# Attention and mixture-of-experts stack on one core: query and key pieces spread in two steps, half 0 of batch 0 first, and a reordered last stage

## The chip, the core and the metric

The kernel runs on one core of one Trainium2 chip. The metric is the device time of one execution in microseconds. A profile of one execution is read beside it: its engines are PE (TensorE matmul), PEld (its weight loads), DVE (VectorE), ACT (ScalarE), POOL (GpSimd) and SP (SyncE, which only issues DMAs).

## The reference, cut to what matters

```python
x = hidden_states                                   # (4, 256, 512)
x = x + attn_a(layernorm(x), Wqkv, q_ln, k_ln, Wout) # 32 heads of 16, causal, ALiBi, clip, layernorm of q and k
x = x + ffn(layernorm(x))                           # x @ W_base + b, plus a top-2-of-8 routed rank-16 product
x = x + attn_b(layernorm(x), Wq, bq, ...)           # 32 heads of 16, causal, with biases
x = x + ffn(layernorm(x))                           # the same ffn weights
```

Both attentions work on four batches of 256 rows. The second has other weights, and biases instead of clip, ALiBi and the layernorm of q and k.

## The kernel before, in words

There are eight stages: `g` = 0 to 3 are the four batches through attention A and the ffn, `g` = 4 to 7 the same batches through attention B and the ffn. A stage works on 256 rows, two tiles `t` of 128 rows. `b` in the code is the stage ahead.

Steps of a stage, by their names in the code: `x_load` (DMA of the rows to `xa`), `ln1_*` (layernorm), `xt` (transpose), `qkv(g, t, n, c)` (products for q, k, v, that is n = 0, 1, 2; four chunks c of three matmuls of 512 columns, since each float32 factor is split in a high and a low part; in stage 0 one plain float32 matmul per chunk), `qkv_out`, `qk_power`, `qk_norm` (clip and layernorm of q and k, into the tile that `normed` names), `turn` (transpose of q or k), `lift` (scale and shift), and then the split of the transposed q (u = 0) and k (u = 1) into three bfloat16 pieces: `piece_high` on ACT, `piece_rest` on DVE, `piece_mid` and `piece_low` on POOL, all in `pieces_t`. `expand(g, n, u)` is six DMAs from `pieces_t` in on-chip memory to `qt` or `kt`, for half n of the heads (16 heads); each head then has its six pairs of pieces stacked along the contraction. SP issues them; in stage 0 ACT issues those of k (`expand_k`).

Then per head `s` (two matmuls) and `s_max` (DVE, peak of each row), per eight heads `peak_pieces`, `peak_turn`, `peak_copy`, `peak_rows` (a small DMA of the peaks into `qt`), per pair of heads `st`, `exp`, `mask`, and per two pairs `pv`, `o_copy`, `o_turn`, `o_norm`. At the end `at` (transpose), `wo`, `wo_out` (adds the residual that `x2_load` brought into `x2`), `ln2_*`, `x2t`, `h` (gate and rank-16 products), `h_out`, `route_*`, `hwt` (transpose of the routed product), `ffn(g, t, c)` (chunks 0 to 3 are the base weights, chunk 4 the routed part, which needs `hwt_low`), `ffn_out`, and `y_store`.

Each engine runs one fixed list. The list comes from `order_of_work` (L251), a small planner in the kernel: `work()` gives each step its engine, an assumed length and what it must come after; the planner then picks, for each engine that is free, the ready step with the lowest rank, and `SHIFT` adds constants per kind of step to the ranks. The real waits are semaphores. `ps_mm` has two banks; a product takes one and gives it back when its output step has read it. `ps_tr` is one bank for all transposes. `ps_s` has two banks for the heads' scores.

Two details matter here. In stage 0 the tile `x2` serves as a second q and k tile for t = 1; in later stages there is one (`qf`), so a product's output at (g, 1) waits until (g, 0) has been turned:

```python
            return x2[:, u, :] if g == 0 and t else qf[:, u, :]      # L478, normed
                    if k >= 4:
                        dve.wait_ge(S["turned"], k - 1)               # L1117, qkv_out
```

And the list of `qkv` takes both tiles' q and k ahead of either tile's v.

Of the kernel before, what the change touches and what calls it, by code (L numbers as in the profile page):

```python
# [24 lines left out]
P = 128  # L25
# [32 lines left out]
PRODUCTS = ("qkv", "wo", "ffn", "h")  # L58
LOAD = dict(PE=1.5, DVE=1.5)
TRANSFER = dict(w_load=(0.8, 2.4), x_load=(1.5, 2.4), x2_load=(1.5, 2.4), y_store=(0.8, 1.8), expand=(2.6, 0.6),  # L60
                expand_k=(2.6, 0.6))
SHIFT = dict(at=(-171.6, -0.79), at_high=(-60.1, 1.29), at_low=(-8.3, 0), exp=(-145.4, -1.05), expand=(170, -1.28),
             expand_k=(-189.2, -0.91), ffn=(13.2, -0.15), ffn_out=(173.5, 0), h=(16.5, 0.57), h_out=(-72.3, -2.06),
             hwt=(-102.1, -0.22), hwt_high=(54.8, -0.64), hwt_low=(338.5, 0.32), land_expand=(-4.4, 0),
             land_expand_k=(16.9, 0), land_w_load=(12.3, 0), land_x2_load=(-3.2, 0), land_x_load=(-6.6, -0.18),
             land_y_store=(6.6, -0.17), lift=(-99.4, 1.42), ln1_norm=(332.5, -0.25), ln1_power=(190.3, -0.95),
             ln1_stats=(387.1, 0), ln2_norm=(-72.1, -0.56), ln2_power=(23.3, 0), ln2_stats=(-161.4, 0.58),
             mask=(-66.1, -1.45), o_copy=(-80.7, -0.34), o_norm=(1.1, 0.46), o_turn=(-48, -0.27),
             peak_copy=(610.6, -0.56), peak_pieces=(-63.6, -0.09), peak_rows=(21.5, 1.09),
             peak_turn=(-167.3, -0.78), piece_high=(-215.9, -0.11), piece_low=(-88.9, 0.35),  # L70
             piece_mid=(203, -0.61), piece_rest=(-194.6, 0.06), pv=(12.3, 0), qk_norm=(369.2, 0),
             qk_power=(-2.2, 0.15), qkv=(11.2, -0.9), qkv_out=(-13.7, 0), route_exp=(-368.2, 2.25),
             route_max=(-23, -2.08), route_rank=(-449.7, 0), route_weight=(-481.1, 1.61), s=(-2.7, 0.43),
             s_max=(-327.1, -0.45), small_constants=(-185, 0), st=(-16.3, 0.83), turn=(-95.9, 0.73),
             w_high=(-320.9, 0), w_load=(68.8, -0.07), w_low=(50.4, -2.4), w_low_pool=(58.7, -0.9),
             wo=(-34.2, 1.48), wo_out=(49.1, 0.7), x2_bias=(-30.7, 0), x2_load=(45.2, 0.32), x2_plus=(-84.9, 0.14),
             x2t=(-47.9, -0.71), x2t_high=(248.5, -1.65), x2t_low=(-232.6, -0.79), x_load=(45.7, 0.81),
             xt=(-79, 0.43), xt_high=(-49.3, -0.18), xt_low=(-52.6, -1.81), y_store=(-94.2, 0.64))
# [7 lines left out]
def work():  # L86
# [6 lines left out]
    def spread(g, n, u):  # L93
        return ("expand", g, n, u) if g or not u else ("expand_k", g, n)
# [9 lines left out]
    for n in range(3 * KC, N_B + KC):  # L104
        add("w_load", (n,), "SP", 0.46, ([("x_load", 1)] if n == 3 * KC else []) +
            [lows(n - STAGED)] +
            ([("qkv", 0, 1, (n - STAGED) // KC, KC - 1)] if n < 3 * KC + STAGED else []), landing=4.0)
    for n in range(N_B + KC):
# [3 lines left out]
        if n >= N_B:  # L112
# [3 lines left out]
            0.69 if on_vector(n) else 1.27, [("w_high", n)])  # L116
    add("constants_in", (0,), "queue", 2.3, [("piece_in", 3 * KC - 1)])
    add("small_constants", (0,), "DVE", 0.5, [("constants_in", 0)])
    for g in range(STAGES):
# [4 lines left out]
            [("xt", b, 1), ("y_store", g - NB, 1)] + ([("piece_in", 3 * KC - 1)] if g == 1 else []), landing=4.0)  # L124
        for t in range(NT):
# [7 lines left out]
            for n in range(3):  # L133
# [5 lines left out]
                elif a and (g or not t):  # L139
                    first.append(("turn", *last, n))  # L140
# [1234 lines left out]
```

## Time and profile before

| what | us |
|---|---|
| median of 3 runs | 525.88 (522.09 to 527.58) |
| the profiled execution, its own time | 526.57 |
| its span, first to last instruction | 524.7 |
| PE busy in the span | 474.2 (90%) |
| DVE, POOL, ACT busy | 362.3, 270.7, 265.3 |
| mean granted TensorE clock | 0.961 |

The times in the rows below are microseconds from the start of the span. The profiled execution took 1.9 us more than its span, and 0.7 us more than the median.

### The profile page before, as it was taken

How to read it: one execution, taken by the hardware profiler on the slowest of the kernel's cores; microseconds unless marked ns; L12 is line 12 of the kernel's file. 1: busy time of each engine (PE TensorE's matmuls, PEld its weight loads, DVE VectorE, ACT ScalarE, POOL GpSimd, SP SyncE). 2: the span in 40 equal slices, each digit the busy share in tenths (PEclk: the TensorE clock that was granted, in tenths of full speed). 3: DMA queues.
4: the chain of work that ended last, by engine and by line, in shares of the span. 5: the costliest groups of instructions: out<-in, count | busy, mean ns of one | idle time of the engine just before them, and what ended most of it. 6: DMA issues, size and time to landing. Idle time of an engine off the chain costs nothing.

```text
span 524.7 us, 11407 instructions
## 1 busy us (share of the span) xinstructions
PE 474.2 (90%) x3784; PEld 347.5 (66%) x3784; DVE 362.3 (69%) x1553; ACT 265.3 (51%) x490; POOL 270.7 (52%) x513
## 2 busy tenths in 40 slices
PE   3992599889999999979999989999999999999766
PEld 1451277557766776768677877788778877676455
DVE  3662677678849998876965896859576866685233
ACT  5574086737752787635534546436444643164320
POOL 4688168727641785337434375358334643463330
PEclk9997599999999999999999999999999999999778
DMA  8929821540057006470325113430433041400101
GB/s 271 171 90 262 195 81 34 151 123 3 3 142 213 11 23 205 144 196 1 96 75 166 41 50 96 132 93 11 134 98 87 25 118 57 128 3 23 62 0 41
DMA packets 42850, 50.58 MB, mean 96 GB/s; under 512 B 6140, under 2 KB 31484, under 8 KB 42748
## 3 DMA queue, kind: packets, MB, share of 16 engines
q1 hardware_dynamic: 39432, 47.89, 32.8%
q10 hardware_dynamic: 3360, 1.97, 1.7%
q8 instruction: 31, 0.51, 0.4%
q14 instruction: 27, 0.22, 0.1%
HBM read 20.08 MB, written 4.19 MB: 46 GB/s over the span
## 4 chain that ended last, share of the span: by engine, by line
PE 61%; DVE 15%; DMA 8%; POOL 6%; ACT 5%; issue 4%; ACTq 1%; POOLq 0%; DVEq 0%
PE ps_mm L638 11%; PE ps_mm L639 10%; PE ps_mm L640 10%; PE ps_pv L747 8%; DVE masked L1154 5%; PE ps_st L721 4%; PE ps_s L703 3%; DMA xa<-x 3%; PE ps_tr L645 3%; PE ps_s L702 3%; DMA qt<-nmt 2%; DMA kt<-pieces_t 2%; PE ps_pv L645 2%; PE ps_st L723 2%; PE ps_mm L791 2%
## 5 line engine op out<-in xcount | busy, mean ns | idle before, releaser
L1154 DVE CUSTOM_DVE_ANT_0 masked<-ps_s,cbf 128x128 f32<-128x128 f32 (+1 forms) x512 | 153.0, 352 | 36.4 <-PE ps_s L703 35.4
L934 ACT ACTIVATE pt<-ps_st 128x768 f32<-128x768 f32 x128 | 103.5, 809 | 65.7 <-PE ps_st L723 48.0
L1055 POOL TENSOR_SCALAR_AFFINE_SELECT pt<-pt 128x512 f32<-128x512 f32 x128 | 82.7, 647 | 104.5 <-ACT pt L934 104.2
L702 PE MATMUL ps_s<-kt,qt 109*128 109x128 bf16 x256 | 54.4, 227 | 15.2 <-DMA kt<-pieces_t 12.5
L703 PE MATMUL ps_s<-kt,qt 109*128 109x256 bf16 x256 | 63.7, 280 | 0.0
L721 PE MATMUL ps_st<-qt,kt 112*128 112x256 bf16 x256 | 57.0, 276 | 5.6 <-DMA qt<-nmt 4.2
L747 PE MATMUL ps_pv<-pt,v 128*17 128x256 f32 (+1 forms) x1024 | 54.7, 331 | 4.7 <-DVE on L1171 2.6
L723 PE MATMUL ps_st<-qt,kt 112*128 112x128 bf16 x256 | 49.0, 218 | 0.0
L638 PE MATMUL ps_mm<-wq_h,xt_h 128*128 128x512 f32 x104 | 48.1, 462 | 0.2 <-issue 0.2
L702 PEld LDWEIGHTS ps_s<-kt,qt 109*128 109x128 bf16 x256 | 24.6, 98 | 35.6 <-issue 21.4
L943 ACT ACTIVATE ot<-ps_pv 128x256 f32<-128x256 f32 x64 | 24.4, 382 | 40.0 <-PE ps_pv L747 39.7
L747 PEld LDWEIGHTS ps_pv<-pt,v 128*17 128x17 f32 x1024 | 23.9, 97 | 29.3 <-issue 9.6
L1154 DVE DVE_READ_ACCUMULATOR2_ANT pm<- 128x1 f32 x512 | 42.4, 83 | 0.0
L639 PE MATMUL ps_mm<-wq_l,xt_h 128*128 128x512 f32 x104 | 41.5, 399 | 0.0
L640 PE MATMUL ps_mm<-wq_h,xt_l 128*128 128x512 f32 x104 | 41.4, 398 | 0.0
L721 PEld LDWEIGHTS ps_st<-qt,kt 112*128 112x128 bf16 x256 | 24.8, 97 | 24.6 <-issue 17.0
L638 PE MATMUL ps_mm<-xt_h,wq_h 128*128 128x256 f32 x128 | 40.0, 313 | 0.0
L1030 POOL TENSOR_TENSOR pieces_t<-rest,pieces_t 128x512 bf16<-128x512 f32 x32 | 37.2, 1164 | 2.7
L639 PE MATMUL ps_mm<-xt_l,wq_h 128*128 128x256 f32 x128 | 36.0, 281 | 0.0
L640 PE MATMUL ps_mm<-xt_h,wq_l 128*128 128x256 f32 x128 | 36.0, 281 | 0.0
L1026 POOL CAST pieces_t<-rest 128x512 bf16<-128x512 f32 x32 | 20.3, 635 | 18.2 <-DVE rest L1136 17.1
L638 PE MATMUL ps_mm<-wb_h,at_h 128*128 128x512 f32 x64 | 29.4, 460 | 0.0
(134 smaller groups left out, 1160.0 us busy)
## 6 DMA issues: line engine op xcount, KB each, us to landing
qt<-pieces_t SPq DMA_DIRECT2D x96, 128.0 KB
kt<-pieces_t SPq DMA_DIRECT2D x84, 128.0 KB
stage<-wqkv SPq DMA_DIRECT2D x18, 256.0 KB, 3.9
xa<-x SPq DMA_DIRECT2D x4, 512.0 KB, 7.2
stage<-wout SPq DMA_DIRECT2D x8, 256.0 KB, 4.2
x<-x SPq DMA_DIRECT2D x4, 512.0 KB, 4.3
mid<-x SPq DMA_DIRECT2D x8, 256.0 KB, 2.5
xa<-mid SPq DMA_DIRECT2D x4, 512.0 KB, 4.3
```

The costliest lines, as they stand in the source:

```text
L638: pe.matmul(dst, a_h(c), b_h(c), start=start, stop=False)
L639: pe.matmul(dst, a_h(c), b_l(c), start=False, stop=False)
L640: return pe.matmul(dst, a_l(c), b_h(c), start=False, stop=stop)
L702: pe.matmul(bank[:, 0:P], qt[0:PEAK, h, 0:P], kt[0:PEAK, h, 0:P], start=True, stop=True)
L703: pe.matmul(bank[:, P:3 * P], qt[0:PEAK, h, P:2 * P], kt[0:PEAK, h, :], start=True, stop=True)\
L721: pe.matmul(bank[:, 0:3 * P].rearrange("p (b q) -> p b q", b=3)[:, 0:3:2, :], kt[0:ROWS, h, 0:P], qt[0:ROWS, h, :].rearrange("p (b q) -> p ...
L723: ins = pe.matmul(bank[:, P:2 * P], kt[0:ROWS, h, P:2 * P], qt[0:ROWS, h, P:2 * P], start=True, stop=True)
L747: ins = pe.matmul(ps_pv[32 * j:32 * j + HD + 1, cols], v[:, g % 2, part, h, :], rhs, start=part == 0, stop=part == 1, skip_group_check=Tru ...
L934: nc.scalar.activation(pt[:, p % PT_RING, :, :], ps_st[:, :].rearrange("p (e f) -> p e f", e=2)[:, :, 0:SEQ + P], ACT.Exp, scale=HD ** -0. ...
L1030: nc.gpsimd.tensor_tensor(part(pieces_t[:, u, 2, :, :], g, t), rest_of(g, u), part(pieces_t[:, u, 1, :, :], g, t), ALU.subtract)\
L1055: nc.gpsimd.affine_select(out=w, in_=w, compare_op=ALU.is_ge, fill=0.0, base=0, pattern=[[0, 4], [1, P]], channel_multiplier=-1).then_inc( ...
L1154: ins = nc.vector.tensor_tensor_reduce(masked[:, h % 2, part], bank[:, part], cbf[:, 3 * P - keys:3 * P], 1.0, -3.0e38, ALU.add, ALU.max, ...
```

## The change

1. `expand` becomes `spread_high` (the three DMAs of a set of six that copy the high piece, issued once `piece_high` is done) and `spread_low` (the three with the middle and low pieces). In stage 0 the planner lists half 0, high and low, ahead of half 1 on each issuing queue.
2. Loads that were issued around that time are listed behind the low q set of half 1 of stage 0: the three `rows` loads (now `row_load`), the loads of `wbase` and all later weights, and `x_load(2)`.
3. `x2` is the second q and k tile in stages 0 and 1, and `x2_load(0)` waits for all turns of stage 1.
4. Last stage: the residual is loaded into `xa` (as soon as `xt(7, 1)` is done) and all sums are made there; `h` writes to the two banks of `ps_s`; `ffn` no longer is listed behind `h` and `x2_plus`; in all stages the routed part of `ffn` is a step of its own, `ffn_low`. `wo` of the last stage is listed behind `at_low` and the ffn of stage 6 only, not behind the residual's load and bias.
5. The planner's `SHIFT` constants are all new and have up to four numbers a kind, and the assumed length of `s_max` is 0.61 instead of 0.56.

```diff
+            return x2[:, u, :] if g < 2 and t else qf[:, u, :]
...
-                    if k >= 4:
-                        dve.wait_ge(S["turned"], k - 1)
+                    own = k - 4 if g < 2 or (g, t) == (2, 0) else k - 2
+                    if own >= 0:
+                        dve.wait_ge(S["turned"], own + 1)
+                    if k >= 2:
+                        dve.wait_ge(S["lnq_shift"], k - 1)
...
-        add("w_load", (n,), "SP", 0.46, ([("x_load", 1)] if n == 3 * KC else []) +
+        add("w_load", (n,), "SP", 0.46, ([("x_load", 1)] if n == 3 * KC else [("spread_low", 0, 1, 0)] if n == 4 * KC else []) +
...
+    add("row_load", (0,), "SP", 1.6, [("spread_low", 0, 1, 0)])
...
-                add(*(("expand", (g, n, u), "SP") if g or not u else ("expand_k", (g, n), "ACT")), 3.9, [("piece_low", g, 1 if a else n, u), ("st", b, PAIRS * (n + 1) - 1)], landing=2.5)
+                add("spread_high" + kind, own, queue, 1.95, [("piece_high", g, 1 if a else n, u),
+                                                             ("st", b, PAIRS * (n + 1) - 1)])
+                add("spread_low" + kind, own, queue, 1.95, [("piece_low", g, 1 if a else n, u), ("spread_high" + kind, *own)])
...
+            def spread(g, n, u, low):
+
+                t = NT - 1 if g < NB else n
                 if g:
                     sp.wait_ge(S["st_done"], NP * (g - 1) + PAIRS * (n + 1))
-                heads = slice(WIDE * GH * n, WIDE * GH * (n + 1))
                 for r, piece in enumerate((PIECES_Q, PIECES_K)[u]):
+                    if (piece > 0) == low:
+                        sp.wait_ge(S[("piece_high", "piece_mid", "piece_low")[piece]], turn_no(g, t, u))
+                        sp.dma_start((qt, kt)[u][r:FENCE:SLOTS, half(n), :],
+                                     pieces_t[:, u, piece, WIDE * n:WIDE * (n + 1), :]).then_inc(S[f"qk_in{n}"], 16)
...
+            first += [("ffn_low", b, 1)] if ends else held
...
+            add("h", (g, t), "PE", 0.97, [("x2t_low", g, t), ("hwt", b), lows(N_GATE - 1)] + [("s_max", g, H - 1)] * ends,
+                take=None if ends else "products")
...
+                first = [("x2t_low", g, t), lows(N_LOW - 1)] + ([] if ends else [("x2_plus", g, t), ("h", g, 1)])
```

## Rows read from the trace of the kernel before

**Rows 1.** Page, part 2: busy tenths and clock, 40 slices of 13.1 us
```profile
PE   3992599889999999979999989999999999999766
PEclk9997599999999999999999999999999999999778
```
**Rows 2.** Waits of PE, whole span: total us, times, longest
```profile
PE ps_s L702 <- DMA kt<-pieces_t: 12.5, 1, 12.5
...
PE ps_st L721 <- DMA qt<-nmt: 4.2, 3, 2.9
```
**Rows 3.** Stretches: length; PE, PEld, DVE, ACT, POOL busy; PE clock, DMA share, GB/s
```profile
41.00:70.00 29.00, 14.86 (x69) 8.87 (x70) 13.36 (x68) 9.15 (x21) 15.22 (x26) 0.65 0.85 197
...
44.00:56.40 12.40, 0.00 (x0) 0.01 (x1) 1.55 (x3) 4.23 (x7) 7.80 (x9) 0.63 1.12 241
56.40:63.80 7.40, 5.90 (x26) 1.85 (x26) 6.67 (x42) 0.27 (x1) 0.83 (x4) 0.50 0.92 216
...
66.00:225.00 159.00, 153.37 (x1279) 109.50 (x1279) 128.35 (x546) 103.27 (x197) 91.74 (x185) 0.99 0.33 96
225.00:240.00 15.00, 11.50 (x74) 9.78 (x73) 9.59 (x45) 4.04 (x8) 6.99 (x15) 0.89 0.57 144
240.00:485.00 245.00, 239.94 (x2151) 187.05 (x2151) 177.64 (x836) 118.68 (x213) 122.81 (x236) 1.00 0.27 77
...
494.00:521.60 27.60, 22.57 (x84) 17.83 (x84) 9.76 (x26) 4.02 (x7) 5.66 (x9) 0.75 0.03 10
```
**Rows 4.** DMA totals of the stretch 39 to 57 us
```profile
DMA packets 3899, 4.69 MB, mean 260 GB/s; under 512 B 401, under 2 KB 2854, under 8 KB 3895
```
**Rows 5.** Timeline around the first spread: start, length, engine, line, out<-in, [idle before]
```profile
32.63 0.63 ACT L897 ACTIVATE pieces_t<-rest 128x512 bf16<-128x512 f32 x1
...
39.13 4.76 SPq L607 DMA_DIRECT2D qt<-pieces_t  x6
...
40.92 1.16 POOL L1030 TENSOR_TENSOR pieces_t<-rest,pieces_t 128x512 bf16<-128x512 f32 x1
...
42.11 4.03 ACTq L837 DMA_DIRECT2D kt<-pieces_t  x6
...
44.58 4.38 SPq L607 DMA_DIRECT2D qt<-pieces_t  x6
...
56.42 0.26 PE L702 MATMUL ps_s<-kt,qt 109*128 109x128 bf16 x1 [12.47 <-DMA kt<-pieces_t]
```
**Rows 6.** Timeline of PE, 60 to 69 us
```profile
60.12 0.29 PE L702 MATMUL ps_s<-kt,qt 109*128 109x128 bf16 x1 [0.18 <-DVE pm L1154]
...
61.36 0.29 PE L702 MATMUL ps_s<-kt,qt 109*128 109x128 bf16 x1 [0.18 <-DVE pm L1154]
...
64.51 0.78 PE L638 MATMUL ps_mm<-wq_h,xt_h 128*128 128x512 f32 x1
...
68.91 0.27 PE L721 MATMUL ps_st<-qt,kt 112*128 112x256 bf16 x1
```
**Rows 7.** Timeline of PE and DVE in the last stage
```profile
497.47 0.51 PE L638 MATMUL ps_mm<-wo_h,at_h 128*128 128x512 f32 x1
...
511.39 0.73 PE L638 MATMUL ps_mm<-wb_h,at_h 128*128 128x512 f32 x1
...
515.77 0.38 PE L645 MATMUL ps_tr<-ident_r,hs 128*128 128x128 f32 x2
517.08 0.50 PE L638 MATMUL ps_mm<-wl_h,hw_h 128*128 128x512 f32 x1 [0.93 <-DVE hw_l L1253]
...
517.88 0.39 PE L638 MATMUL ps_mm<-wb_h,at_h 128*128 128x512 f32 x1
...
521.16 0.40 PE L640 MATMUL ps_mm<-wl_h,hw_l 128*128 128x512 f32 x1
...
495.78 0.69 DVE L1178 TENSOR_TENSOR at_l<-ps_tr,at_h 128x512 fp32r<-128x512 f32 x1 [1.83 <-ACT at_h L949]
...
514.63 0.42 DVE L1249 TENSOR_TENSOR hs<-hs,pr 128x256 f32<-128x256 f32 x1
```

More of the change, by code:

```diff
@@ L57 @@
 TAKEN_BY = {"wo_out": "wo", "ffn_out": "ffn", "h_out": "h", "qkv_out": "qkv", "piece_rest": "qkv"}
-PRODUCTS = ("qkv", "wo", "ffn", "h")
+SINGLE = ("route_max", "route_exp", "route_rank", "route_weight", "hwt", "hwt_high", "hwt_low", "x_load", "x2_load")
+PRODUCTS = ("qkv", "wo", "ffn", "ffn_low", "h")
 LOAD = dict(PE=1.5, DVE=1.5)
[L60 to L78, printed above, removed]
@@ L138, in work @@
                     pass
-                elif a and (g or not t):
-                    first.append(("turn", *last, n))
+                elif a and g:
+                    first.append(("turn", *((g - 1, t) if g == 1 else (1, 0) if (g, t) == (2, 0) else last), n))
                 elif a:
@@ L209, in work @@
             ends = g == STAGES - 1
-            first = [("at_low", g, 0 if ends else 1), ("x2_load", g)]
+            first, held = [("at_low", g, 0 if ends else 1)], [("x2_load", g)]
             if g % NB == 0:
@@ L218, in work @@
                     take="products" if c == 0 else None)
-            add("wo_out", (g, t), "DVE", 0.69, [("wo", g, t, KC - 1)], give="products")
+            add("wo_out", (g, t), "DVE", 0.69, [("wo", g, t, KC - 1)] + held, give="products")
             add("ln2_stats", (g, t), "DVE", 0.9, [("wo_out", g, t)])
@@ L285, in order_of_work @@
     for k in steps:
-        first, apart = shift.get(k[0], (0.0, 0.0))
-        rank[k] += first + apart * (k[1] if len(k) > 2 else 0)
+        first, apart, begin, end = (*shift.get(k[0], ()), 0, 0, 0, 0)[:4]
+        rank[k] += first
+        if len(k) > 2 or k[0] in SINGLE:
+            rank[k] += apart * k[1] + (begin if k[1] == 0 else end if k[1] == STAGES - 1 else 0)
     head = {kind: 0 for kind in queue}
@@ L346, in order_of_work @@
                         needs[u] -= 1
+                        came[u] = now
     return order, now
@@ L352, in build @@
     plan, _ = order_of_work()
-    mm_units = [s[:4] if s[0] == "qkv" else s[:3] for s in plan if s[0] in ("wo", "h", "ffn", "qkv")]
+    mm_units = [s[:4] if s[0] == "qkv" else s[:3] for s in plan
+                if s[0] in ("wo", "ffn", "qkv") or s[0] == "h" and s[1] < STAGES - 1]
     mm_units = list(dict.fromkeys(mm_units))
@@ L623, in _ @@
                     .then_inc(S["extra_in"], 16)
-            for n in range(3):
-                load_rows(n)
-            does = {"x_load": x_load, "x2_load": x2_load, "y_store": y_store, "expand": expand,
+            does = {"row_load": row_load, "x_load": x_load, "x2_load": x2_load, "y_store": y_store, "spread_high": spread_high, "spread_low": spread_low,
                     "w_load": w_load}
```

164 lines of the change are left out of this document (107 added, 57 removed).

## Prediction

> **What bounds the kernel now.** I read the page's 40 slices first [rows 1]: PE is at nine tenths or more almost everywhere except in three places, the first 13 us, the slices from 39 to 66 us, and the last 40 us; in the last two the granted clock falls too. Then the stretches [rows 3]: from 66 to 225 us PE is busy 153.37 of 159.00 us, from 225 to 240 us 11.50 of 15.00, and from 240 to 485 us 239.94 of 245.00 us, at a clock of 0.99 to 1.00 in the two long ones. So for 419 us the order of work hardly matters as long as PE has something to do: 5.6 + 3.5 + 5.1 = 14.2 us of idle in all. DVE, the next engine, is busy 128.35 of 159.00 us in the first of them, so it is no bound. Hence work that PE gets done earlier is worth its length at the end, if PE finds other work later. The waits of PE say what the hole is [rows 2]: one of 12.5 us, on the DMAs that spread k into `kt`. The rest of its named waits are small beside it.
>
> The hole in the timeline [rows 5]: the high piece of q's second tile is made by ACT at 32.63 to 33.26, k's low piece by POOL at 40.92 to 42.08. SP issues q's six DMAs of half 0 at 39.13, ACT those of k at 42.11 to 46.14, SP the six of half 1 at 44.58. The first score matmul starts at 56.42, 14.3 us after k's last piece was there. The reason is traffic, not issue: from 39 to 57 us 4.69 MB move at 260 GB/s [rows 4], and the DMA share of 44 to 56.4 us is 1.12, that is full [rows 3]. Half 0 is 12 DMAs of 16 partitions x 16 heads x 256 x 2 bytes, 1.57 MB; the other 3.1 MB are half 1 and loads that nobody waits for yet, and half 0 lands with them. PE meanwhile has products that it could do (`qkv` of stage 1: tile 1's q and k, and both v's) but its list holds them back, since tile 1 needs the one q and k tile free and v is listed behind it.
>
> **Term 1, the start.** What is wasted from 41 to 70 us, the most that can come back: idle 29.00 - 14.86 = 14.1 us; 5.90 us of PE work at clock 0.50 [rows 3], which at 1.00 would take half, 2.95; and an estimated 1 for the products that follow before the clock is back. Sum 18 us.
>
> *When half 0 lands now.* The order of pieces stays: k's low piece at about 42.1, then three DMAs instead of six behind it, by the 4.03 / 6 = 0.67 us each of [rows 5] until 44.1. Six of the twelve (high) and q's low three can be gone before. If 1.57 MB alone had to pass from 39.1 at 260 GB/s, it would be 6.0 us, 45.1. If all of half 1's q (0.79 MB, which SP issues while ACT still issues k) goes in between, 9.1 us, 48.2. I take 46.5, between them and nearer the first, because the q set's high pieces can start at 33.3 when the queue is loose. So the scores begin 56.4 - 46.5 = 9.9 us earlier (8.2 to 11.3).
>
> The Trainium skill speaks against counting on strict order (DMA: Bandwidth & Descriptors, section "Issuing engines are not separate DMA queues"): transfers issued by SP and by ACT run on the same engines and interleave. Half 1's q set on SP would then mix with half 0's k set on ACT. By that rule the landing is the 48.2 above and the gain 8.2 instead of 9.9; no row here separates the two queues' packets in time.
>
> *What PE does until then.* Four units of `qkv` (1,1,q), (1,1,k), (1,0,v), (1,1,v), 12 matmuls each; a matmul at full clock follows the one before after (521.16 - 517.88) / 14 = 0.234 us [rows 7], so 11.2 us. PE ran out at 56.42 - 12.47 = 43.95 [rows 5]. From the first score to the first `st` it is 68.91 - 56.42 = 12.5 us [rows 5, 6], set by DVE (two heads per 61.36 - 60.12 = 1.24 us [rows 6], eight heads 5 us) and by the chain of peaks; that stays. So the first `st` comes at 46.5 + 12.5 = 59 us, and between 43.95 and 59 (15 us) PE has 11.2 us of products and 20 heads of scores, 384 columns or 0.17 us each at full clock (512 take 0.234), 3.5 us: nearly full, and the clock has no reason to fall. Before, its first such product started at 64.51 [rows 6], so by 68.9 it had done at most 4.4 us of this work, some at half clock, say 3 us. So at the first `st` the new kernel is 9.9 us earlier and some 8 us of PE work ahead: ceiling 18.
>
> Of the 8 us I count 3. Once the products are used up, attention of stage 0 has less beside it, and DVE, POOL and ACT must carry it faster than before: DVE is at 81% of its time from 66 to 225 us [rows 3], so where PE's load falls it can go about a fifth quicker, 26 us (66 to 92, where PE was full) shrink by some 4 to 5. POOL also gets back what it did in the hole, 7.80 us of weight splitting and pieces [rows 3], whose loads now come later; that takes 1 to 2 off. Term 1: 13 us, from 7 (landing at 48.2 and a little new idle) to 18. If the extra tile buys nothing, the 9.9 stand alone.
>
> The extra tile costs its wait: DVE now waits for `lnq_shift` of the product before, behind which `s_max` of heads is queued. POOL's chain of three small operations is 1.2 us; it has run by then in the old order, since `turned` of k - 1 implied it. I cost it at nothing, up to 1 us where DVE gets there first. `x2_load(0)` behind stage 1's turns, the row loads and `x_load(2)` behind the spread: needed by `wo_out(0)`, `x2_plus(0)` and stage 2, all some tens of us later; nothing, at most 1 us.
>
> **Term 2, the tail.** Now [rows 7]: the routed product is ready for its transpose at 514.63 + 0.42 = 515.05, but PE is in `ffn` tile 0 and takes it at 515.77: 0.7 us. Then the routed part starts at 517.08, and behind it stand tile 1's twelve base matmuls from 517.88 (2.8 us) before the last one ends at 521.56. After the change all base chunks can run before 517 (in PE's waits ahead of either `h`, and from the second `h`, behind which tile 0's start now at 511.39, to 515), so behind `hwt_low` only six matmuls are left, 6 x 0.234 + 0.17 = 1.6 us: end of PE at 518.6 instead of 521.56, 3.0 us. `wo`: its third chunk needs `at_low`, done at 495.78 + 0.69 = 496.47, and starts at 497.47; with the first two chunks in PE's holes before the last transpose, 1.0 us. Sum 4.7. The clock is the unknown: 0.75 over 494 to 521.6 us [rows 3], 22.57 us busy. More work in the gaps may lift it (up to 2 us more), an `at_low` wait inside `wo` may keep it low (the same 2 us less). I take 4.5, from 2.5 to 6.5.
>
> **Term 3, the middle.** The planner's constants are all new, so the order changes in every stage. There are 14.2 us of idle to win or to lose against; nothing in the rows says which. I count 0, from 4 less to 5 more.
>
> **Sum.** 526.57 - 13 - 4.5 = 509.1 on the profiled execution; its own time is 0.7 above the median, so 508.4 by the median, rounded to 509.
>
> **Rivals.**
> - *Only the start's shift, and the products ahead are given back.* Attention of stage 0 becomes bound by its chain (DVE, peaks, POOL with the split weights), and holes open at 60 to 110 us. Then 7 to 10 of term 1, 3 of term 2: 513 to 518, say 516. For it: POOL's and DVE's load in that stretch. Against: they are at 58% and 81%.
> - *Everything comes back:* 18 and 6: 502, perhaps 500. For it: PE had work at all times in the middle.
> - *It does not do what it says:* PE's or ACT's list puts something ahead, ACT's issue of k's DMAs stands behind a norm, or half 0 still lands with the loads, at 52 or later, and PE, filled with products for 11 us, then waits. Then 4 or less from the start, 1 to 2 from the tail, minus a few us of the middle: 522 to 527, no change.
> - *Slower.* The small DMA of peak rows: `st` waited 4.2 us for it in three places, 2.9 in the longest [rows 2]. There are 32 of them. High pieces are now spread before the rest is made, so the traffic of the next stage's spread (12 DMAs a half) moves toward the time at which a stage's own last peak rows travel, and they queue behind it. At 2.9 us each it eats the gain of 17.5 from six collisions on, of 14 boundaries of a half; at ten collisions, 29 us, it is 12 us slower, 537.
>
> **How the numbers follow.** This kernel's runs spread by about 1% (522 to 528), so faster or slower within 1% is no change. Chances: forecast (504 to 513) 0.48; shift only (513 to 520.6) 0.25; everything (below 504) 0.10; no change 0.11; slower 0.06. Range 501 to 520: it leaves out the last two and a little of the third. Faster by over 1%: 0.48 + 0.25 + 0.10 = 0.83.
>
> **What would show it.** The wait of PE on `kt<-pieces_t` falls from 12.5 us to under 3; the first `ps_s` matmul lies at 45 to 49 us and the first `ps_st` at 57 to 61; matmuls of `wq_h,xt_h` lie between 44 and 56 us; the clock in slices 4 and 5 stays near full. From 66 us on PE has no more than 14 us idle up to the last 40. At the end fewer than ten product matmuls follow `hw_l`. Wrong would be: half 0 landing after 50 us, a new hole of several us between 60 and 110 us, or waits of `ps_st` on `qt<-nmt` above 8 us in total.

## The result and the profile after

The changed kernel takes 521.26 us (median of 20 runs, 517.09 to 526.23), the kernel before 524.58 in the 20 runs beside it (521.19 to 529.98). The ratio is 0.9943 [0.9922, 0.9964]: 3.0 us less, not the 17.5 forecast, and outside the range. The profiled execution took 521.37 us, its span 518.8, its clock 0.974.

The page first: busy tenths and clock in 40 slices of 13.0 us, against [rows 1].

```profile
PE   3995877889999999899999899999999999999776
PEclk9999958999999999999999999999999999999979
```

Slices 4 and 5 (39 to 65 us) were at two and five tenths, with the clock falling; they are now at five and eight, at full clock. But seven, seven, eight and eight tenths follow in slices 6 to 9, where nine, nine, eight and eight had stood, and the low clock is in slice 6 (65 to 78 us), behind the first scores rather than ahead of them.

The stretches of the changed kernel: length; PE, PEld, DVE, ACT, POOL busy; PE clock, DMA share, GB/s.

```profile
41.00:51.50 10.50, 5.25 (x23) 3.73 (x22) 3.83 (x7) 4.42 (x7) 5.21 (x10) 1.00 1.11 243
51.50:61.00 9.50, 8.92 (x50) 6.34 (x50) 7.83 (x40) 1.34 (x2) 1.70 (x7) 1.00 0.81 226
61.00:92.00 31.00, 22.23 (x177) 12.55 (x178) 20.59 (x111) 21.26 (x46) 24.35 (x41) 0.72 0.39 113
92.00:125.00 33.00, 29.93 (x240) 20.29 (x241) 22.76 (x102) 20.47 (x37) 17.16 (x41) 0.95 0.30 86
41.00:92.00 51.00, 36.40 (x250) 22.63 (x250) 32.25 (x156) 27.02 (x55) 31.27 (x57) 0.83 0.62 161
125.00:300.00 175.00, 168.97 (x1430) 129.20 (x1432) 136.14 (x592) 97.91 (x182) 92.53 (x183) 1.00 0.34 99
300.00:480.00 180.00, 177.25 (x1606) 138.18 (x1594) 135.04 (x629) 86.56 (x157) 93.58 (x174) 1.00 0.27 78
```

And of the kernel before, in stretches that were not shown:

```profile
61.00:92.00 31.00, 30.46 (x223) 21.79 (x223) 25.15 (x124) 20.75 (x44) 21.82 (x47) 0.89 0.20 66
41.00:92.00 51.00, 36.86 (x251) 24.97 (x252) 31.36 (x154) 26.22 (x54) 32.35 (x60) 0.80 0.56 137
92.00:125.00 33.00, 28.86 (x247) 18.76 (x245) 23.55 (x113) 20.44 (x37) 17.56 (x38) 1.00 0.39 108
125.00:300.00 175.00, 168.58 (x1428) 126.15 (x1426) 138.07 (x596) 98.60 (x182) 87.61 (x177) 0.99 0.34 99
300.00:480.00 180.00, 176.37 (x1589) 138.39 (x1588) 132.18 (x616) 85.39 (x155) 95.49 (x180) 1.00 0.27 75
```

The row to compare is that of 41 to 92 us: 36.86 us busy in 251 matmuls before, 36.40 in 250 after. PE filled the wait for `kt`, and by 92 us it has done no more than before, counted in matmuls: from 61 to 92 us it idles 8.8 us, where it had idled 0.5. Idle from 41 to 92 is 14.1 us before and 14.6 after; from 92 to 480 it is 14.2 and 11.9. That agrees with where the two stand when stage 6 ends: its last `ffn_out` starts at 484.65 us before and at 482.37 after, 2.3 us earlier. From there to the end of the span it is 40.05 us before and 36.4 after, 3.6 less. Of the 5.9 us between the spans, the start and the middle gave 2.3 and the tail 3.6. These are two single profiles, and they differ by more than the timed runs do: the profiled execution of the kernel before took 2.0 us more than the median of its 20 runs, that of the changed one 0.1 more. So 5.9 stands for 3.0, and the shares of start and tail are no firmer than that.

PE's waits, against [rows 2] (total us, times, longest):

```profile
PE ps_s L753 <- DVE pm L1217: 6.4, 11, 1.7
PE ps_s L753 <- DMA kt<-pieces_t: 4.9, 3, 3.2
...
PE ps_st L772 <- DMA qt<-nmt: 0.9, 2, 0.6
```

The start, against [rows 5] and [rows 6]. From the timeline:

```profile
42.68 1.63 SPq L621 DMA_DIRECT2D row<-rows  x3
43.61 0.62 ACTq L891 DMA_DIRECT2D kt<-pieces_t  x1
44.41 2.38 SPq L616 DMA_DIRECT2D stage<-wbase  x4
44.80 1.91 ACTq L891 DMA_DIRECT2D kt<-pieces_t  x3
46.84 1.13 SPq L616 DMA_DIRECT2D stage<-wgate  x2
51.53 0.22 PE L753 MATMUL ps_s<-kt,qt 109*128 109x128 bf16 x1 [3.19 <-DMA kt<-pieces_t]
```

and from the chain, the last DMA of half 0 (start, length to its landing):

```profile
43.61 7.79 DMA kt<-pieces_t
```

Half 0 is issued by 44.2 us and lands at 51.4. Meanwhile SP, whose own queue is past q's low pieces of both halves, issues the loads that stand "behind" the spread, and ACT goes on to half 1.

### The profile page after: what moved, and what is told of

Same layout as the page of the kernel before. It is cut to its first block, busy times and chain, and to the rows that moved or that the text cites. A ratio compares the mean times of both kernels' runs of the same rounds, so it can differ in the third digit from the quotient of the medians.

```text
span 518.8 us, 11436 instructions
## 1 busy us (share of the span) xinstructions
PE 472.5 (91%) x3784; PEld 347.4 (67%) x3784; DVE 362.6 (70%) x1553; ACT 265.9 (51%) x490; POOL 271.4 (52%) x513
## 4 chain that ended last, share of the span: by engine, by line
PE 64%; DVE 12%; ACT 6%; DMA 5%; SPq 4%; POOL 4%; issue 4%; ACTq 1%; POOLq 0%
PE ps_mm L689 12%; PE ps_mm L690 10%; PE ps_mm L691 10%; PE ps_pv L798 7%; PE ps_st L772 5%; PE ps_s L754 4%; SPq L654 4%; DVE masked L1217 4%; PE ps_tr L696 3%; DMA kt<-pieces_t 3%; PE ps_s L753 2%; PE ps_mm L712 2%; PE ps_pv L696 2%; PE ps_st L774 2%; ACT rest L914 2%
## 5 line engine op out<-in xcount | busy, mean ns | idle before, releaser
L994 ACT ACTIVATE pt<-ps_st 128x768 f32<-128x768 f32 x128 | 103.7, 810 | 66.0 <-PE ps_st L774 55.9
L772 PE MATMUL ps_st<-qt,kt 112*128 112x256 bf16 x256 | 58.5, 282 | 2.8 <-ACT pt L994 1.7
L774 PE MATMUL ps_st<-qt,kt 112*128 112x128 bf16 x256 | 50.3, 223 | 0.0
L689 PE MATMUL ps_mm<-wq_h,xt_h 128*128 128x512 f32 x104 | 46.8, 450 | 2.1 <-DVE xt_l L1161 1.6
L1229 DVE RECIPROCAL rc<-ps_pv 128x8 f32<-128x8 f32 x64 | 13.0, 203 | 31.7 <-PE ps_pv L696 31.2
L689 PE MATMUL ps_mm<-wo_h,at_h 128*128 128x512 f32 x64 | 29.0, 453 | 1.4 <-DVE at_l L1241 1.4
```

The lines of the kernel that those rows point to most:

```text
L689: pe.matmul(dst, a_h(c), b_h(c), start=start, stop=False)
L772: pe.matmul(bank[:, 0:3 * P].rearrange("p (b q) -> p b q", b=3)[:, 0:3:2, :], kt[0:ROWS, h, 0:P], qt[0:ROWS, h, :].rearrange("p (b q) -> p ...
L774: ins = pe.matmul(bank[:, P:2 * P], kt[0:ROWS, h, P:2 * P], qt[0:ROWS, h, P:2 * P], start=True, stop=True)
L994: nc.scalar.activation(pt[:, p % PT_RING, :, :], ps_st[:, :].rearrange("p (e f) -> p e f", e=2)[:, :, 0:SEQ + P], ACT.Exp, scale=HD ** -0. ...
```

## The experiments

Where steps change places, a function `placed` takes them from the planner's list and puts them right behind the step named last; MOVES holds such pairs. Ratios are against the kernel before, with 95% intervals, and each run has one profile; landings are the end of the chain's DMA, first and later scores are the starts of `s` matmuls of 256 columns. Four theories stood, and they have these letters here only (in the expectations "Theory A" and "Theory B" are those of each run): (A) the landing; (B) attention of stage 0 has a pace of its own, given back behind it, whatever lies beside it; (C) the list leaves PE without work; (D) the new order of the middle costs.

### The tail and the loads

**tail_alone**: the kernel before with the last stage alone as in the change.

```diff
+    ([('x2_load', 7)], ('expand', 7, 1, 1)),
+    ([('wo', 7, 0, 0)], ('st', 7, 14)),
+    ([('wo', 7, 0, 1)], ('o_turn', 7, 5)),
...
+    ([('ffn', 7, 1, 0), ('ffn', 7, 1, 1), ('ffn', 7, 1, 2), ('ffn', 7, 1, 3), ('hwt', 7), ('ffn', 7, 0, 4), ('ffn', 7, 1, 4)], ('h', 7, 1)),
```

> The kernel before with its order kept and only the last stage changed as in part 4 (residual into xa early, h in the two banks of ps_s, base chunks of ffn ahead of the routed part, two chunks of wo in earlier gaps). Theory (the tail's gain is whole and the start's is nil): from the last ffn output of stage 6 to the end of the span the kernel before takes 524.7 - 484.65 = 40.0 us and the changed one 518.8 - 482.37 = 36.4; this kernel takes about 36.5 and is 3.5 us faster than before, ratio 0.993, the whole of the changed kernel's gain. Rival (the start holds most of the gain and the tail's is lost to the low clock): within 1 us of before, ratio 0.998 or more.

Measured: 0.9977 [0.9947, 1.0007], 521.59 us; span 521.2, 35.7 us from the last `ffn_out` of stage 6 to the end, 4.3 less than before. The span shows the forecast size; the timed runs show 1.2 us with 1.6 to either side, too coarse to confirm it alone.

**loads_behind**: the changed kernel, and SP waits for the landing of half 0 before the row loads and all behind them.

```diff
+                sp.wait_ge(S["qk_in0"], qk_landed(0))
```

> The changed kernel with one wait more: SP issues the rows loads, and all that is listed behind them, only when half 0 has landed. Theory (the 3.1 MB that SP issues from 42.7 us on travel beside k's pieces from ACT's queue, and this makes half 0 land at 51.4 instead of 46.5): k's set lands by 47 to 48, the first score matmul starts there, PE's wait on kt falls from 3.2 us to under 1; the end moves little, 0 to 2 us less, because a hole of PE at 61 to 92 us takes it back. Rival (the landing is set by half 1's q set and the issue of the DMAs): first score within 1 us of 51.5.

Measured: 0.9966 [0.9934, 0.9999], 521.71 us. Half 0 landed at 49.3:

```profile
43.43 5.91 DMA kt<-pieces_t
```

So without the loads beside it half 0 lands 2.1 us earlier, in one profile each. The first score came 2.1 us earlier (49.53), stage 1's first score 1.9 (95.02), and the time did not follow within its interval.

### Filling PE

**stage2_forward**: 22 steps, up to stage 2's first q and k products, from behind 96 us into the new hole.

```diff
+    ([('xt', 2, 0)], ('pv', 0, 0)),
...
+    ([('qkv', 2, 0, 0, 0)], ('o_turn', 0, 0)),
...
+    ([('qk_power', 2, 0, 0)], ('piece_low', 1, 0, 1)),
...
+    ([('qkv', 2, 0, 1, 3)], ('st', 0, 7)),
```

> The changed kernel with 21 steps moved in its lists and nothing else: layernorm, transposes, and the q and k products of tile 0 of stage 2 (8 chunks, 24 matmuls, 5.6 us) go into the hole of PE at 61 to 92 us, where PE is busy 22.2 of 31.0 us at clock 0.72. Theory A (PE had nothing listed there, since the four products of stage 1 were used up at 60 us and those of stage 2 stand at 99 to 109 us, while before they stood at 88 to 96): PE is busy 27 or more of these 31 us, the clock is above 0.85, and the kernel is 4 to 7 us faster than the changed one, ratio to before about 0.983. Theory B (the stretch is bound by DVE, POOL and ACT, busy 20.6, 24.4 and 21.3 of 31 us, and the chain of attention): the moved work delays attention by as much, the ratio stays 0.993 to 0.996.

Measured: 1.0151 [1.0123, 1.0180], 531.21 us, slower. PE was not filled: busy 23.14 of the 31 us from 61 to 92, 22.23 after the change. Stage 1's first score moved from 96.96 to 107.25. One of POOL's and one of PE's rows in its timeline show how:

```profile
91.82 0.58 POOL L1086 TENSOR_SCALAR veq<-mvq 128x1 f32<-128x1 f32 x1 [3.78 <-DVE mvq L1188]
```

```profile
94.07 1.09 PE L833 MATMUL ps_pv<-pt,v 128*17 128x256 f32 x16 [3.04 <-POOL pt L1150]
```

POOL stood 3.8 us at a `qk_power` that came too early in its list, with masks of stage 0 behind it; the next `pv` on PE waited 3.0 us for such a mask.

**both**: the two edits together.

> The wait of the run before last and the 21 moved steps together. Theory A: first score at 47 to 48 us and no hole behind it: 2 us more than the moved steps alone, ratio about 0.979. Theory B: ratio 0.993 to 0.996, as the changed kernel.

Measured: 1.0104 [1.0059, 1.0150], 529.74 us, not clearly different from stage2_forward alone: holding the loads back doesn't mend it.

**stage2_forward_2**: the same without `qk_power`, and with later places.

```diff
+    ([('qkv', 2, 0, 0, 0)], ('st', 0, 4)),
...
+    ([('qkv', 2, 0, 1, 3)], ('o_turn', 0, 2)),
```

> As stage2_forward, with the placement mended: qk_power of stage 2 stays where the changed kernel has it (in the first try POOL stood 3.8 us in it, waiting for DVE, with a mask behind it, and PE waited 3.0 us for that mask), and the layernorm steps stand where their inputs are ready. Theory A: PE is busy 27 or more of the 31 us from 61 to 92, and the kernel is 3 to 6 us faster than the changed one, ratio to before about 0.985. Theory B: whatever is put there delays the attention by its length or more, ratio 0.994 or above.

Measured: 1.0040 [1.0010, 1.0070], 525.98 us.

```profile
61.00:92.00 31.00, 24.91 (x182) 15.09 (x184) 21.34 (x105) 20.92 (x46) 23.34 (x43) 0.78 0.33 95
```

PE is 2.7 us busier there than after the change, yet stage 1's scores came 1.8 us later (98.71), and the kernel is slower than the changed one: by 5 us of the timed runs, of which its profile shows little (it took 522.54 us, 3.4 less than the median). (C) fell: work in the hole lengthens attention by about what it fills, 48.4 us between the two first scores instead of 45.4.

**v_held**: stage 1's two v products from 44 to 60 us into 66 to 84 us.

```diff
+    ([('qkv', 1, 0, 2, 0)], ('st', 0, 0)),
...
+    ([('qkv', 1, 1, 2, 3)], ('st', 0, 6)),
```

> The changed kernel with the two v products of stage 1 (8 chunks, 5.6 us of PE) moved in its lists from 54 to 60 us to behind the first, second and later st steps (66 to 84 us), and their two outputs on DVE with them. Theory A (what the second tile and the early products bring is given back, since PE has too little beside the attention of stage 0 from 61 to 92 us and its clock falls to 0.72): the same work lies in the gaps, the clock there is above 0.85, the first st comes 1 to 3 us earlier, and the kernel is 2 to 4 us faster than the changed one, ratio to before 0.987. Theory B (that stretch is bound by DVE and by chains, not by a want of listed products): no change against the changed kernel, 0.993 to 0.996.

Measured: 0.9985 [0.9950, 1.0019], 522.58 us; PE busy 25.14 us from 61 to 92, and stage 1's first score 45.4 us behind stage 0's, as without the edit. Half 0 landed late in this run (first score 53.04), which is most of the difference to the changed kernel. Without the v products among the scores the first `st` followed the first score after 13.0 us instead of 14.6.

**products_later**: all four products of stage 1 back behind the first scores (24 steps), with everything else of the change.

```diff
+    ([('qkv', 1, 1, 0, 0)], ('turn', 1, 0, 0)),
+    ([('qkv', 1, 1, 0, 1)], ('s', 0, 13)),
...
+    ([('qkv', 1, 1, 2, 3)], ('st', 0, 6)),
```

> The changed kernel with all four products of stage 1 that its second q, k tile lets run ahead (16 chunks, 11.2 us) put back among the scores and st steps of stage 0, about where the kernel before has them; the early landing of half 0 stays. Theory A (the tile and the early products are worth nothing; PE idles in the hole or behind it): within 1.5 us of the changed kernel, ratio 0.992 to 0.998, with PE idle before 51.5 us and full from 61 to 92 us. Theory B (they do hold a part of the gain): 4 us or more slower than the changed kernel, ratio over 1.001.

Measured: 1.0045 [1.0016, 1.0073], 525.07 us. The products ahead are worth about 5 us inside the changed kernel: 0.9943 with them, 1.0045 without. The first `st` came 12.6 us after the first score.

**pieces_first**: stage 1's pieces earlier in POOL's list, the splits of weights behind masks.

```diff
+    ([('piece_mid', 1, 0, 0), ('piece_low', 1, 0, 0)], ('mask', 0, 0)),
+    ([('w_low_pool', 20)], ('mask', 0, 1)),
...
```

> The changed kernel with POOL's list from 66 to 82 us turned round: the pieces of stage 1's tile 0 ahead of five weight splits (in the changed kernel ready at 68.6 us and taken at 79.2), and the turns, lifts and pieces of tile 1 earlier with them. Theory C (the weight splits, which the later loads pushed from the hole at 44 to 56 us into the attention, hold back the split of q and k and with it the scores of stage 1): the first score of stage 1 comes 2 us or more ahead of 96.9 and the kernel is 2 to 5 us faster than the changed one. Theory A (DVE): no more than 1 us.

Measured: 1.0124 [1.0083, 1.0165], 529.68 us. Stage 1's first score came at 103.41. A load on SP's queue waits for an earlier weight's split to free its buffer, and stage 1's spread stands behind the load: SP waited 10.9 us for such a split, its first DMA of stage 1's spread went out at 91.19 us (86.17 in the changed kernel), and PE waited 4.05 us for `kt` ahead of stage 1's first score.

### Half 0 alone

**half0_alone**: loads_behind, and neither queue issues half 1 before half 0 has landed.

```diff
+                if g == 0 and n == 1 and not low:
+                    sp.wait_ge(S["qk_in0"], qk_landed(0))
...
+                if n == 1 and not low:
+                    act.wait_ge(S["qk_in0"], qk_landed(0))
```

> loads_behind with both queues also waiting for half 0 before they issue anything of half 1. In loads_behind the first score came at 49.5 us (51.5 in the changed kernel, so the loads were 2.0 of the 4.9 us by which the landing missed the 46.5 forecast), with 1.78 MB moved from 41 to 49.5 us. Theory (the rest is half 1's traffic, which interleaves with k's set of ACT's queue): k's last DMA, issued by 43.4, lands 2 to 3 us later, the first score comes at 46 to 47 us. Rival (a spread's own rate and the issue set it): 48.5 to 49.5 us. The time of the kernel: within 3 us of the changed one either way, as half 1 then comes later.

Measured: 0.9884 [0.9840, 0.9927], 518.07 us in 4 runs. **half0_alone_2** is the same kernel again:

> half0_alone once more, with more runs. If unmixed landing is worth what the first four runs said: ratio 0.986 to 0.991. If that was chance: 0.991 to 0.996, as half0_scores_first and the changed kernel.

Measured: 0.9898 [0.9860, 0.9936], 518.15 us in 12 runs. That is 2.4 us below the changed kernel's 0.9943, and the first four lie 4.1 us below changed_again beside them; the interval of either set touches the changed kernel's (0.9922 to 0.9964), but both sets lie on the same side of it. The traces show 1 us of it, at stage 1's first score. The landing in the first of the two:

```profile
44.18 2.69 DMA kt<-pieces_t
```

46.9 us, where the forecast had 46.5 (47.0 in half0_alone_2). The first score is at 49.25, since PE's list has product chunks ahead of it:

```profile
48.95 0.39 PE L694 MATMUL ps_mm<-wq_h,xt_l 128*128 128x512 f32 x1
49.18 0.23 PE L756 MATMUL ps_s<-kt,qt 109*128 109x128 bf16 x1
```

**half0_scores_first** moves heads 0 and 1 ahead of those chunks:

```diff
+    ([('s', 0, 0), ('s', 0, 1)], ('qkv', 1, 1, 0, 3)),
```

> half0_alone (ratio 0.988 in four runs; half 0 landed at 46.9 us there, yet the first score came at 49.2, as PE's list has a chunk of a product ahead of it) with the first two scores listed two chunks earlier. If the landing is what counts: first score at 47.5 to 48 us, the kernel 0 to 2 us faster than half0_alone, ratio 0.984 to 0.990. If only DVE's and POOL's pace counts from there: ratio 0.987 to 0.991. If half0_alone was luck: 0.993 to 0.997 as the changed kernel.

Measured: 0.9920 [0.9889, 0.9951], 519.54 us: no gain over half0_alone. But the edit did not bring the earlier score that it was to test: half 0 landed at 47.6, the first score still came at 49.25, since the product chunks that are left ahead of it began 1.6 us later (44.91 instead of 43.34), and the last six matmuls of them followed one another after 0.43 us, at a granted clock of 0.50. So this run says nothing of what an earlier score would bring.

**changed_again** is the changed kernel once more, as the run beside them:

> The changed kernel itself beside the three others, on their chip. Ratio to before 0.992 to 0.997 as in its 20 runs; the first score within 1 us of 51.5, and from 61 to 92 us PE busy 21 to 24 us.

Measured: 0.9962 [0.9933, 0.9992], 521.24 us, first scores at 51.14 and 97.07; last `ffn_out` of stage 6 at 485.81, 3.4 us later than in the first profile of the same kernel. So a difference of 2 to 3 us in one span proves nothing by itself.

### Which engine sets the pace

**fewer_maxima**: DVE leaves out the 32 maxima of the first row tile of stage 0 (their place holds zeros).

```diff
+                    if g == 0 and t == 0:
+                        continue                  # s_max
```

> The changed kernel, leaving out in stage 0 the maxima of the first row tile (32 DVE instructions of 128x128 with their readouts, 0.29 us each, 9.4 us of DVE; the peaks of those rows are then 0). Theory A (DVE, busy 28 of the 40.5 us from the first score to 92 us, sets the pace of stage 0's attention, so products taken out of PE's list there gain nothing): the first score of stage 1 comes 4 us or more earlier than the changed kernel's 96.9, and the kernel is 4 to 8 us faster than it, ratio to before about 0.984. Theory B (DVE is not it; the chain of peaks, the split on POOL and the lifts on ACT are): 0 to 2 us, ratio 0.991 to 0.995.

Measured: 0.9936 [0.9904, 0.9967], 521.38 us: no faster than the changed kernel.

```profile
61.00:92.00 31.00, 22.53 (x188) 13.21 (x192) 15.98 (x65) 22.91 (x49) 27.20 (x47) 0.80 0.41 123
```

DVE is at 52% here and PE no busier (22.53 of 31.00, 22.23 with all maxima). From the first score of stage 0 to that of stage 1 it is 42.9 us instead of 45.4, for 9.4 us less on DVE. DVE alone is not the bound, though this one profile gives it a part.

**splits_on_dve** takes from POOL what it splits of the later weights and gives it to DVE.

```diff
+    plan = [("w_low", n[1]) if n[0] == "w_low_pool" and splits_on_vector(n[1]) else n for n in order_of_work()[0]]
```

> The changed kernel with the nine weight splits 16 to 24 made by DVE (0.69 us each) at the places in the order where POOL made them (1.27 us each). POOL loses 11.4 us of work between 58 and 75 us, DVE gets 6.2. Theory C (POOL is what sets stage 0's attention and the split of stage 1's q and k; DVE has slack, as fewer_maxima showed): masks and pieces come earlier, the first score of stage 1 lies 2 to 4 us ahead of the changed kernel's 97.0, the kernel is 2 to 5 us faster, ratio 0.985 to 0.990. Theory A' (the chain of st, exp and mask with the lifts on ACT goes at its own pace, whoever splits the weights): within 1 us, ratio 0.992 to 0.998.

Measured: 1.0014 [0.9983, 1.0045], 523.96 us.

```profile
61.00:92.00 31.00, 23.59 (x173) 13.72 (x170) 25.69 (x134) 18.98 (x42) 13.62 (x29) 0.72 0.26 81
```

POOL's busy time in the stretch fell from 24.35 to 13.62 us and the interval is 46.35 us. POOL's length alone is not the bound; the run is no clean test, since DVE's rose from 20.59 to 25.69. Its start was also late (k's last low DMA issued at 46.63 us, first score 56.04), so **half0_splits_on_dve** puts the same edit on half0_alone:

> The same move in half0_alone. If landing and POOL add up: ratio 0.980 to 0.985. If neither counts by itself: 0.988 to 0.994.

Measured: 0.9952 [0.9928, 0.9977], 520.74 us, first scores at 51.24 and 97.57: 46.3 us again.

### The change in parts

**old_tail**: the changed kernel with the old list in the last stage.

```diff
+    ([('wo', 7, 0, 0), ('wo', 7, 0, 1)], ('at', 7, 1)),
...
+    ([('x2_load', 7)], ('y_store', 6, 1)),
...
```

> The changed kernel with the last stage in the old order (residual loaded behind stage 6's stores, bias after the last mask, wo after the last transpose, all of ffn behind both h, routed part of tile 0 ahead of tile 1's base chunks). Theory (the tail is nearly the whole gain): from stage 6's last ffn output to the end 39.5 to 40.5 us instead of 36.4, ratio to before 0.999 to 1.003. Rival (the start holds half of the gain): ratio 0.996 to 0.998.

Measured: 0.9971 [0.9941, 1.0002], 523.43 us; 39.5 us from the last `ffn_out` of stage 6 to the end, 3.1 us more than with the new tail (36.4, 36.5). The span is the theory's, the ratio the rival's.

**spread_alone**: the kernel before, and in stage 0 alone high pieces first, half 1 behind the landing of half 0, the loads behind both.

```diff
+    ([('x_load', 2), ('w_load', 16), ('w_load', 17), ('w_load', 18), ('w_load', 19), ('x2_load', 0)], ('expand', 0, 1, 0)),
...
+                if g == 0:
+                    if n == 1:
+                        sp.wait_ge(S["qk_in0"], qk_landed(0))
...
```

> The kernel before with its own lists, tail and q, k tiles; only the spread of stage 0 is changed: high pieces first, half 1 not issued before half 0 has landed, and wbase's loads, x_load(2) and x2_load(0) behind both, with their splits on ACT and POOL behind the first peaks. Theory (the early landing is worth its length where the list behind keeps all of its work, and the changed kernel lost it because its list has 3 product units less between the two first scores): first score at 47 to 50 us instead of 56.5, the first score of stage 1 some 46.7 us behind it (94 to 97), the kernel 5 to 8 us faster than before, ratio 0.985 to 0.990. Rival (the attention of stage 0 has room only once the loads and splits that were in the hole are paid, as in the changed kernel): the interval grows to 50 us or more and the ratio is 0.994 to 1.001.

Measured: 0.9946 [0.9914, 0.9979], 521.16 us. From its stretches and its timeline:

```profile
61.00:92.00 31.00, 28.45 (x214) 20.66 (x213) 22.97 (x105) 22.86 (x48) 27.37 (x50) 0.95 0.33 109
```

```profile
48.22 0.27 PE L731 MATMUL ps_s<-kt,qt 109*128 109x128 bf16 x1 [3.60 <-DMA kt<-pieces_t]
```

The scores begin 8.2 us earlier than before, PE is busy where the changed kernel is not, but stage 1's first score is at 101.04, only 2.1 earlier: the interval grew from 46.65 to 52.8 us, as the rival had it, and 4.2 of these 6.1 us lie ahead of the first `st`, where POOL now makes the four splits of the loads that were put off (5.0 us, from 60.6). That these splits are the cause is likely and not shown. An earlier landing with nothing ahead gave 2.8 us.

**spread_and_tail**: both parts on the kernel before.

> spread_alone and tail_alone together. If both parts add up: ratio 0.980 to 0.987, better than half0_alone. If the start's gain is nil: 0.996 to 0.999, as tail_alone.

Measured: 0.9902 [0.9868, 0.9937], 519.51 us. Without the third part of the change (the extra tile in batch 1) and without the new constants it is at least as fast as the whole change (0.9943 [0.9922, 0.9964]), and no different from half0_alone. It lies between the two ranges expected; the two parts measured alone give 0.9946 x 0.9977 = 0.9923, so they add within the intervals.

## Why the prediction was right and wrong

The forecast was 17.5 us less, and 3.0 came. What failed is term 1, the start, counted at 13 us: half 0 landed 4.9 us later than taken, and the products done ahead were given back.

A table of starts in us, read from the timelines (s0: first score of stage 0; st0: its first `ps_st`; s1: first score of stage 1; f6: last `ffn_out` of stage 6):

| kernel | s0 | st0 | s1 | s1 - s0 | f6 | f6 to end |
|---|---|---|---|---|---|---|
| before | 56.48 | 68.91 | 103.13 | 46.65 | 484.65 | 40.05 |
| after | 51.59 | 66.18 | 96.96 | 45.4 | 482.37 | 36.4 |
| changed_again | 51.14 | 65.77 | 97.07 | 45.9 | 485.81 | 36.5 |
| half0_alone | 49.25 | 64.68 | 95.98 | 46.7 | 480.72 | 36.2 |
| v_held | 53.04 | 66.06 | 98.44 | 45.4 | 483.38 | 36.3 |
| products_later | 51.51 | 64.12 | 100.02 | 48.5 | 485.16 | 36.0 |
| stage2_forward_2 | 50.35 | 64.55 | 98.71 | 48.4 | 483.56 | 36.4 |
| spread_alone | 48.28 | 64.96 | 101.04 | 52.8 | 480.58 | 37.2 |

**Term 1, the landing (9.9 us): wrong, 4.9.** The step that failed is "If 1.57 MB alone had to pass ... I take 46.5": it did not pass alone. The DMA share from 41 to 51.5 us is 1.11, that is full, at 243 GB/s, and half 0 landed at 51.4. Three landings split it: 51.4 with both, 49.3 with the loads held, 46.9 with half 1 held too, so 2.1 us would be the loads' and 2.4 half 1's. The sum of the two is the firmer figure: with both held half 0 landed at 46.9 to 47.6 in three profiles, while with neither held it landed between 50.2 and 55.9 in nine. The loads were the surprise: the list sets them behind q's low pieces on SP's queue, but k's low pieces are on ACT's and issued later. The Trainium skill says that transfers issued by different engines run on the same 16 DMA engines and interleave (DMA: Bandwidth & Descriptors, section "Issuing engines are not separate DMA queues"), and the traces agree, by these landings. I had weighed it for half 1 alone and priced it at 1.7 us (48.2 instead of 46.5), where the two together cost 4.5.

**Term 1, "of the 8 us I count 3": wrong, nearly nothing is left.** The second step that failed, "where PE's load falls it can go about a fifth quicker, 26 us ... shrink by some 4 to 5", assumed that attention without products beside it goes faster. From the first score of stage 0 to stage 1's it took 46.65 us with six units of products in it (four of stage 1, two of stage 2), and 45.4 with fewer than three. So at s1 the changed kernel is 6.2 us earlier, but two units of stage 2 (24 matmuls of 0.234 us, 5.6 us), which the kernel before ran from 86 to 96 us, are still to do, and run from 99 to 109. What remains is 0.6 us there, and 2.3 at the end of stage 6 (changed_again was behind the kernel before at that point, so this is within the scatter of single profiles).

The table says where in the 45 us it went. From the first `st` to s1 it is 34.2 us before and 30.8 after: attention did go faster, by 3.4 of the 4 to 5 us forecast, but 14.7 us of products (63 matmuls) had left that stretch. And "that stays", said of the 12.5 us from first score to first `st`, failed as well: it was 14.6, and `st` came at 66.2, not 57 to 61. The forecast let the products run in gaps between the scores for nothing, but PE takes its list in order, and they held the scores up: the eighth head's came 7.5 us after the first (51.5 to 59.0), where 5 us had been counted for eight heads. Without the v products there it was 13.0 us (v_held), without any 12.6 (products_later).

That is the first rival's mechanism, "the products ahead are given back", with a smaller shift than it had; the time lies just outside its 513 to 520.6. A part of the third rival came too: half 0 landed with the loads, at 51.4 where it had named 52, and PE, filled with products, then waited 3.2 us. By its own words on 1% the forecast would call the result no change, to which it gave 0.11. I had argued against the first rival with the busy shares of single engines (58% and 81%). Shares that low don't say that a chain of steps, each on another engine, can go faster.

*What the runs show of the cause:* it is not DVE's length alone (fewer_maxima), nor, less cleanly, POOL's (splits_on_dve, half0_splits_on_dve), nor a lack of listed work (stage2_forward_2, v_held, and stage2_forward worst). Filling PE delays the chain, because every engine takes its list in order; stage2_forward shows one such delay, POOL's 3.8 us at `qk_power` and PE's 3.0 us at the mask behind it. *What stays open:* which of the hand-overs sets the 45 to 47 us when nothing is put in. Taking load off DVE shortened it by 2.5 us, moving POOL's left it, taking from two engines at once was not tried. The low clock of 61 to 92 us (0.72) may be part of it, but v_held had 0.83 there with the same interval, and products_later 0.99 with a longer one.

One rival was left untested, stage 1's own spread. In the changed kernel the chain that released stage 1's first score ends so (start, length; the lift and high piece of k on ACT, then SP's issues one after another, then the landing):

```profile
85.52 1.40 ACT rest L914 x4
86.94 0.64 ACT pieces_t L957
87.58 0.44 SPq L654
...
93.59 0.60 SPq L654
94.24 2.54 DMA kt<-pieces_t
96.77 0.14 issue
96.91 0.22 PE ps_s L753
```

In the kernel before the same chain runs mostly over PE's products up to 96.7 us. From the first DMA of stage 1's spread to the first score it was 9.8 to 12.2 us in the thirteen profiles read for it, 11.0 before and 10.8 after, whatever the edit. So about a quarter of the 45 us is a piece that no edit was aimed at, and none shortened it by much. In the changed kernel, stage2_forward_2 and pieces_first PE waited for that landing (0.27, 1.08 and 4.05 us); in half0_alone it did not, so the spread would not be the only bound.

**Not given back entirely.** Inside the changed kernel the early products are worth 5 us (products_later), yet on the kernel before the earlier landing alone gave 2.8 us, and landing and tail 5.1. Landing and tail add; the third part does not: the changed order of the first two stages depends on the early products, and in the timed runs gains nothing over the old order with an early landing.

**The extra tile's wait, 0 to 1 us:** right. From 38 to 60 us DVE's products wait only for PE (3.5 us at the tile `x2`, 1.2 at `qf`), none for POOL's `lnq_shift`.

**Term 2, the tail (4.5, 2.5 to 6.5): the mechanism right, the size within its range by single spans and below it by timed runs.** 3.6 us less from stage 6's end (3.5 in changed_again, 4.3 in tail_alone, 3.1 by old_tail). By timed ratios it is 1.2 us alone (0.9977, within 1.6 of it), 1.5 in old_tail (0.9971 against 0.9943) and 2.3 on top of spread_alone (0.9902 against 0.9946): same direction, rather smaller. A part of the 3.6 is the clock of two single profiles. From the last `ffn_out` of stage 6 to the end, before, after, and in spread_alone, which has the old tail:

```profile
484.65:524.70 40.05, 28.64 (x154) 20.83 (x152) 13.33 (x34) 7.98 (x14) 9.65 (x14) 0.79 0.10 34
482.37:518.80 36.43, 25.59 (x158) 18.31 (x156) 13.21 (x34) 8.79 (x15) 7.22 (x12) 0.91 0.06 22
480.58:517.80 37.22, 25.49 (x154) 18.21 (x152) 13.33 (x34) 7.99 (x14) 9.65 (x14) 0.91 0.10 36
```

Of the 3.6 us, 3.05 are shorter busy time of PE at a clock of 0.91 instead of 0.79, and 0.6 less idle; the old tail at 0.91 took 37.2 us, 0.8 more than the new. Over all profiles the old tail took 37.2 to 40.05 us in three and the new one 34.6 to 38.1 in seventeen. Whether the new order itself raises the clock is not shown. Against [rows 7]:

```profile
494.18 0.80 PE L689 MATMUL ps_mm<-wo_h,at_h 128*128 128x512 f32 x1 [1.41 <-DVE at_l L1241]
494.77 0.63 PE L690 MATMUL ps_mm<-wo_l,at_h 128*128 128x512 f32 x1
...
508.94 0.44 PE L689 MATMUL ps_mm<-wb_h,at_h 128*128 128x512 f32 x1
...
513.99 0.50 PE L689 MATMUL ps_mm<-wl_h,hw_h 128*128 128x512 f32 x1 [0.93 <-DVE hw_l L1316]
...
515.26 0.40 PE L691 MATMUL ps_mm<-wl_h,hw_l 128*128 128x512 f32 x1
```

Six matmuls behind `hw_l`, as forecast, and the last one ends at 515.7, 3.1 us before the span does. But PE waits 1.41 us for `at_l` ahead of `wo`, whose matmuls then follow each other after 0.43 us instead of 0.234, the low level of the clock (granted 0.50), up to 500.3: the forecast named this as what could hold the gain down.

**Term 3, the middle (0): right.** From 125 to 480 us PE idles 10.1 us before and 8.8 after; (D) fell.

**The marks.** Right: products between 44 and 56 us, the clock in slices 4 and 5, fewer than ten matmuls at the end, no slower rival (`st` on `qt<-nmt` waits 0.9 us in all, 4.2 before). Wrong: first score 51.5, not 45 to 49; first `st` 66.2, not 57 to 61; `kt` waits 3.2 us at most and 4.9 in all, not under 3; PE idles 19.1 us from 66 to 480, not at most 14; and two of the three signs given for being wrong appeared, half 0 after 50 us and a hole between 60 and 110. One slip of the sum is too small to matter: 508.4 rounds to 508, not 509.

## What to carry to other kernels

Listing a transfer behind another holds it back only on its own queue: ask for each set what the other queues issue before it lands, and if one landing starts the whole kernel, hold the rest until it (here 0.9884 and 0.9898 against 0.9943 for three waits; 0.9920 with the same waits and two scores moved). Filling a hole with work that was already running beside something else moves the hole, unless that something gets shorter by as much: before counting such a gain, find how long the neighbour takes with less beside it. And price a part of a change in more than one span, with the clock of each beside it, since the same kernel's stage boundaries differed by 3.4 us between two profiles.

## What was not expected of the hardware

The same order of spreads landed half 0 at different times: the first score came at 51.6 (after), 51.1 (changed_again), 51.8 (old_tail), 52.1 (fewer_maxima), 50.4 (stage2_forward_2), 53.0 (v_held) and 53.4 us (stage2_forward), at 239 to 256 GB/s from 41 to 51.5 us. What shifts it is open. And the wait for half 0 on both queues cost no throughput that mattered: from 41 to 51.5 us half0_alone moved only 139 GB/s, and was the fastest kernel of the changed order all the same (0.9884, 0.9898).
